# Attention's output kept with dimensions on partitions, and reciprocal sums transposed in its place

### What does this kernel compute?

```python
qkv = einsum('bsd,dhf->bshf', x, w_qkv) + b_qkv          # then rotary q and k
scores = q @ k.T / sqrt(192) + alibi                      # per head, causal mask
attn = softmax(scores) @ v
x = layernorm(x + einsum('bshd,hdm->bsm', attn, w_out) + b_out)
h = silu(lin(x, w1)) * lin(x, w2)                         # 256 -> 1024
h = gelu(lin(h, h1)); h = gelu(lin(h, h2))                # 1024 -> 1024, twice
out = layernorm(x + lin(h, w3))                           # 1024 -> 256
```

### Which lines change?

In `attention` the reciprocal of the row sums is written 64 columns wide for each head, transposed on TensorE into the PSUM bank of the product with V, copied by ScalarE, and multiplied into the product, which stays with dimensions on partitions. The entries of the output leave the ring of three banks. Attention's scratch in DRAM has the layout of the output product's left operand, so `feed_forward` loads it into `at_lo` and splits it there, without transposes. x has a buffer of its own, `x_next`, loaded one chunk ahead; the next chunk's attention output is loaded and split before the end of a chunk; the up product runs six tiles of its first half of tokens ahead of the second half.

```diff
-ENTRIES = []
-for _t in range(NT):
-    for _h in range(2):
-        ENTRIES += [(_t, _h, _g) for _g in range(len(turn_groups(_t)))]
-    if _t:
-        ENTRIES.append((_t - 1, 2, 0))
-ENTRIES.append((NT - 1, 2, 0))
+ENTRIES = [(_t, _h, _g) for _t in range(NT) for _h in range(2) for _g in range(len(turn_groups(_t)))]
...
-            def copy_o(n, t):
-                act.wait_ge(pv_done, n * NT + t + 1)
-                act.activation(o_sb[:, t % 2, :], ps_v[:, t % 2, :], ACT.Copy).then_inc(o_copied, 1)
+            def copy_inverse(n, t):
+                act.wait_ge(inv_turned, n * NT + t + 1)
+                act.activation(inv_wide[:, t % 2, :], ps_v[:, t % 2, 1, :], ACT.Copy).then_inc(inv_copied, 1)
...
                         evacuate(n, t, 1)
+                        if t:
+                            copy_inverse(n, t - 1)
...
             def invert(n, t):
+
                 dve.wait_ge(exped, n * 2 * NT + 2 * t + 2)
-                dve.reciprocal(row_inv[:, t, :], row_sum[:, t, :]).then_inc(inverted, 1)
+                if t >= 2:
+                    dve.wait_ge(inv_turned, n * NT + t - 1)
+                dve.reciprocal(inv_rows[:, t % 2, :, :],
+                               row_sum[:, t, :].rearrange("p (h a) -> p h a", a=1).to_broadcast([P, 2, DH])) \
+                    .then_inc(inverted, 1)
 
             def norm(n, t):
-                e = (t, 2, 0)
-                dve.wait_ge(inverted, n * NT + t + 1)
+                dve.wait_ge(pv_done, n * NT + t + 1)
+                dve.wait_ge(inv_copied, n * NT + t + 1)
                 dve.wait_ge(stored[t % 4], n * (NT // 4 * 16) + (t // 4 + 1) * 16)
...
+                dve.tensor_tensor(o_turned[:, t % 4, :], ps_v[:, t % 2, 0, :], inv_wide[:, t % 2, :], ALU.mult) \
+                    .then_inc(normed, 1)
...
-                        if t >= 2:
-                            norm(n, t - 2)
                         if ahead:
                             add_bias(n, t + 2, 0)
...
                             reduce_piece(n, PIECE_STEP.index(t))
+                        if t:
+                            norm(n, t - 1)
                         invert(n, t)
-                    norm(n, NT - 2)
...
+                    if t:
+
+                        pe.wait_ge(normed, n * NT + t)
                 for k in keys:
...
-            def turn_o(n, t):
-                e = (t, 2, 0)
-                ring_wait(n, e)
-                pe.wait_ge(o_copied, n * NT + t + 1)
-                pe.transpose(ps_t[:, bank(e), 0:P], o_sb[:, t % 2, :], ident[:]).then_inc(turned, 1)
+            def turn_inverse(n, t):
+                pe.wait_ge(inverted, n * NT + t + 1)
+                pe.transpose(ps_v[:, t % 2, 1, :], inv_rows[:, t % 2, :, :].rearrange("p h d -> p (h d)"), ident[:]) \
+                    .then_inc(inv_turned, 1)
...
+                        if t:
+                            turn_inverse(n, t - 1)
                         turn(n, t, 1)
-                        if t:
-                            turn_o(n, t - 1)
...
+OPENING = 6
+TURN_AT = 4
+UP_ORDER = [(m, h) for h in range(HALVES) for m in range(OPENING)] + \
+    [(m, h) for h in range(HALVES) for m in range(OPENING, MT)]
...
+        x_next = sb("x_next", [P, TT, DM])
...
+                    if s == SLAB_HID and not last:
+                        sp.wait_ge(x_added, c * TT + 2 * TT)
+                        hold(sp, sp_passed)
+                        load_x(c + 1)
+                    if s == SLAB_DOWN - 1 and not last:
+
+                        load_attn(sp, c + 1, 0)
                     load_slab(s + SLOTS)
+                    if s == SLAB_DOWN - 1 and not last:
+                        load_attn(sp, c + 1, 1)
...
+            def attn_high(c, half):
+                for j in range(4):
+                    if j % 2 == 0:
+                        act.wait_ge(attn_loaded[2 * half + j // 2], c * 16 + 16)
+                    ks = slice(j * PIECE_K, (j + 1) * PIECE_K)
+                    act.activation(at_hi[:, half, ks, :], at_lo[:, half, ks, :].bitcast(F32), ACT.Copy) \
+                        .then_inc(attn_hi_ready, 1)
...
+            def attn_low(c, half):
+                for j in range(4):
+                    dve.wait_ge(attn_hi_ready, c * 8 + half * 4 + j + 1)
+                    ks = slice(j * PIECE_K, (j + 1) * PIECE_K)
+                    dve.tensor_tensor(at_lo[:, half, ks, :], at_lo[:, half, ks, :].bitcast(F32),
+                                      at_hi[:, half, ks, :].bitcast(F32), ALU.subtract).then_inc(attn_lo_ready, 1)
...
                     moments_of(g)
+                    with dve.If(c < CHUNKS - 1):
+                        attn_low(c + 1, g)
                     normalize(1, g, out_ready)
...
-                turn_attn(0)
-                turn_attn(1)
                 pe.wait_ge(*wait_loaded(c, 0))
                 pe.wait_ge(*wait_loaded(c, 1))
                 for t in range(TT):
-                    if t + 2 < TT:
-                        turn_attn(t + 2)
-
-                    pe.wait_ge(attn_lo_ready, c * 2 * TT + 2 * t + 2)
+                    if t % 2 == 0:
+
+                        pe.wait_ge(acc_read, c * TT + t + 2)
                     for half in range(2):
-                        rows_out(t, half, half, at_hi, at_lo, True)
+                        if t % HT == 0:
+                            pe.wait_ge(attn_lo_ready, c * 8 + t // HT * 4 + 2 * half + 2)
+                        rows_out(t, half, half, at_hi, at_lo, attn_tile, True)
...
```

More of the change, by code:

```diff
@@ L64, in turn_groups, with same_bank @@
     return [(k, min(4, t + 1 - k)) for k in range(0, t + 1, 4)]
-ENTRIES = []
-for _t in range(NT):
-    for _h in range(2):
-        ENTRIES += [(_t, _h, _g) for _g in range(len(turn_groups(_t)))]
-    if _t:
-        ENTRIES.append((_t - 1, 2, 0))
-ENTRIES.append((NT - 1, 2, 0))
+ENTRIES = [(_t, _h, _g) for _t in range(NT) for _h in range(2) for _g in range(len(turn_groups(_t)))]
 PLACE = {e: i for i, e in enumerate(ENTRIES)}
 N_ENTRIES = len(ENTRIES)
+def same_bank(i):
+    if i >= RING:
+        return i - RING, False
+    return next(j for j in reversed(range(N_ENTRIES)) if j % RING == i), True
 def by_act(e):
     t, h, g = e
-    if h == 2:
-        return False
     if t >= NT - 2:
@@ L456, in attention @@
         pt = sb("pt", [P, 2, 2, NT, P])
-        o_sb = sb("o_sb", [P, 2, P])
-        o_nat = sb("o_nat", [P, 4, 2 * DH])
+        inv_rows = sb("inv_rows", [P, 2, 2, DH])
+        inv_wide = sb("inv_wide", [P, 2, P])
+        o_turned = sb("o_turned", [P, 4, P])
         ident = sb("ident", [P, P])
@@ L485, in attention @@
         pv_done = sem("pv_done")
-        o_copied = sem("o_copied")
         inverted = sem("inverted")
+        inv_turned = sem("inv_turned")
+        inv_copied = sem("inv_copied")
+        normed = sem("normed")
         stored = [sem(f"stored_{i}") for i in range(4)]
@@ L557, in _ @@
                                     load_piece(it, u, r + 1)
-                            wait_evacuated(sp, n, (t, 2, 0))
+                            sp.wait_ge(normed, n * NT + t + 1)
                             hold(sp, sp_passed)
-                            dst = attn_dram[b * NT + t, :, bass.ds(g * 4 + u * 2, 2), :]
-                            sp.dma_start(dst, o_nat[:, t % 4, :].rearrange("p (h d) -> p h d", h=2)) \
+                            half, tile = divmod(t % TT, TT // 2)
+                            cols = bass.ds((2 * g + u) * BANK + tile * P, P)
+                            sp.dma_start(attn_dram[b * (NT // TT) + t // TT, half, :, cols], o_turned[:, t % 4, :]) \
                                 .then_inc(stored[t % 4], 16)
@@ L767, in ring_wait @@
             def ring_wait(n, e):
[L768 to L772, removed]
+                i, in_pair_before = same_bank(PLACE[e])
+                wait_evacuated(pe, n - 1 if in_pair_before else n, ENTRIES[i])
             def turn(n, t, head):
@@ L880, in feed_forward @@
         rows_with_lo = sb("rows_with_lo", [1, 1], I32)
-        attn = hb_lo[:].bitcast(F32)
-        at_hi, at_lo = hb_hi, ha_lo
+        at_hi, at_lo = (x[:].rearrange("p k t -> p (k t)").rearrange("p (h k t) -> p h k t", h=HALVES, k=MT)
+                        for x in (hb_hi, hb_lo))
+        attn = hb_lo[:].rearrange("p k t -> p (k t)").bitcast(F32)
+        QUARTER = MT // 2 * BANK
+        PIECE_K = MT // 4
         ps_m = ctx.enter_context(nc.psum_tensor("ps_m", [P, 4, BANK], F32))
@@ L896, in feed_forward @@
         x_biased = sem("x_biased")
-        attn_loaded = [sem(f"attn_loaded_{i}") for i in range(TT // 2)]
-        attn_turned = sem("attn_turned")
+        x_added = sem("x_added")
+        attn_loaded = [sem(f"attn_loaded_{i}") for i in range(4)]
         attn_hi_ready = sem("attn_hi_ready")
@@ L901, in feed_forward @@
         acc_done = sem("acc_done")
+        acc_read = sem("acc_read")
         step_done = sem("step_done")
@@ L926, in feed_forward, with load_attn @@
```

(115 more changed lines are left out.)

51 lines of the change are left out of this document (17 added, 34 removed).

### What did one profiled run look like?

How to read it: one execution, slowest core, us unless ns; L and a number is a source line. 1 busy time by engine, 2 the same in 40 slices (tenths; PEclk the granted TensorE clock), 3 DMA queues, 4 the chain that set the end, 5 groups by cost and what they waited for, 6 DMA issues and landing times. The chain is left out here.

```text
span 2979.2 us, 64863 instructions
## 1 busy us (share of the span) xinstructions
PE 2717.1 (91%) x22514; PEld 2213.6 (74%) x22514; DVE 1614.3 (54%) x3601; ACT 1422.8 (48%) x2637; POOL 787.7 (26%) x817
## 2 busy tenths in 40 slices
PE   5999499999999999999899899899699899899898
PEld 4888377777777777777776777777588878888787
DVE  6888266566566566566566566566351441532523
ACT  2000366566566566556556556556343243243342
POOL 3676422422422422432432422432300000000000
PEclk9999799999999999999999999999899999999999
DMA  4777312112112212202202212202334444444444
GB/s 145 232 221 205 137 38 79 65 37 80 65 37 80 71 31 79 75 28 79 76 27 79 72 30 79 76 27 79 144 114 142 170 142 143 169 142 167 145 142 155
DMA packets 147974, 305.77 MB, mean 103 GB/s; under 512 B 20660, under 2 KB 63412, under 8 KB 141112
## 3 DMA queue, kind: packets, MB, share of 16 engines
q1 hardware_dynamic: 129592, 267.09, 26.0%
q10 hardware_dynamic: 18048, 34.25, 3.7%
HBM read 201.64 MB, written 99.61 MB: 101 GB/s over the span
## 5 line engine op out<-in xcount | busy, mean ns | idle before, releaser
L689 DVE CUSTOM_DVE_ANT_0 rows<-ps_s,bias 128x1024 f32<-128x1024 f32 (+6 forms) x482 | 479.9, 1033 | 335.3 <-PE ps_s L763 335.3
L633 ACT ACTIVATE rows<-rows,row_min 128x256 f32<-128x256 f32 (+14 forms) x480 | 600.0, 1253 | 26.6 <-issue 17.7
L641 ACT ACTIVATE pt<-ps_t 128x512 f32<-128x512 f32 (+3 forms) x800 | 402.8, 537 | 417.9 <-PE ps_t L781 416.3
L781 PE MATMUL ps_t<-ident,rows 128*128 128x128 f32 x4320 | 575.6, 281 | 3.8
L801 PE MATMUL ps_v<-pt,v 128*64 128x128 f32 x8704 | 564.3, 278 | 9.0 <-DVE pt L699 8.6
L801 PEld LDWEIGHTS ps_v<-pt,v 128*64 128x64 f32 x8704 | 469.9, 137 | 116.4 <-issue 83.8
L781 PEld LDWEIGHTS ps_t<-ident,rows 128*128 128x128 f32 x4320 | 467.8, 141 | 89.7 <-issue 63.8
L699 DVE COPY pt<-ps_t 128x512 f32<-128x512 f32 (+2 forms) x480 | 280.1, 600 | 236.6 <-PE ps_t L781 231.2
L763 PE MATMUL ps_s<-k_hi,q_hi 64*128 64x512 f32 (+2 forms) x1284 | 283.7, 438 | 132.3 <-DVE row_min L689 77.3
L763 PEld LDWEIGHTS ps_s<-k_hi,q_hi 64*128 64x128 f32 x1284 | 123.9, 189 | 215.3 <-DVE row_min L689 115.3
L689 DVE CUSTOM_DVE_ANT_0 rows<-ps_s,bias,row_min 128x128 f32<-128x128 f32 (+7 forms) x256 | 199.7, 816 | 130.9 <-PE ps_s L763 130.9
(11 more groups left out here) (111 smaller groups left out, 4030.4 us busy)
## 6 DMA issues: line engine op xcount, KB each, us to landing
slab_hi<-slab_scratch SPq DMA_DIRECT2D x100, 512.0 KB, 3.6
slab_lo<-slab_scratch SPq DMA_DIRECT2D x100, 512.0 KB, 4.5
qk_scratch<-turned_qk SPq DMA_DIRECT2D x272, 64.0 KB, 2.2
qk_scratch<-turned_qk ACTq DMA_DIRECT2D x272, 64.0 KB, 2.4
q_raw<-qk_scratch SPq DMA_DIRECT2D x17, 1024.0 KB, 5.7
k_raw<-qk_scratch SPq DMA_DIRECT2D x17, 1024.0 KB, 7.5
v<-v_scratch SPq DMA_DIRECT2D x17, 1024.0 KB, 9.9
v_scratch<-v_rows SPq DMA_DIRECT2D x16, 1024.0 KB, 4.6
```

Source lines behind the costliest of these rows:

```text
L633: act.activation(r, r, ACT.Exp, bias=row_min[:, t, head, last:last + 1], scale=-1.0, accum_out=row_sum[:, t, head:head + 1]).then_inc(expe ...
L641: act.activation(pt[:, t % 2, head, k0:k0 + k, :], ps_t[:, bank(e), 0:k * P].rearrange("p (k c) -> p k c", k=k), ACT.Copy).then_inc(out_by ...
L689: dve.tensor_tensor_reduce(rows_of(t)[:, head, k0:k0 + w], ps_s[:, head, 0:w], bias[:, head, off:off + w], 1.0, row_min[:, t, head, c - 1: ...
L781: last = pe.transpose(ps_t[:, bank(e), j * P:(j + 1) * P], rows_of(t)[:, head, (k0 + j) * P:(k0 + j + 1) * P], ident[:])
```

### How long did it take before?

| | us |
|---|---|
| time, median of 3 runs (lowest to highest) | 2983.18 (2983.03 to 2983.58) |
| the profiled execution: its time / its span | 2981.18 / 2979.2 |
| busy over the span: TensorE / VectorE / ScalarE / GpSimd | 2717.1 / 1614.3 / 1422.8 / 787.7 |
| busy from 400 to 2050 us (attention, 1650 us): TensorE / VectorE / ScalarE | 1532.45 / 987.60 / 1003.56 |
| busy from 2356 to 2564 us (one chunk, 208 us): TensorE / VectorE / ScalarE | 198.22 / 78.09 / 77.78 |

### What did the forecast say?

TensorE was taken to bound the feed-forward stage: 53 us gained there, 45 us lost net in attention, 8 us gained in sum. As VectorE's delay might hide better, the likeliest time was put at 2968 us, between 2922 and 3020.

### Faster or slower?

Faster: a run takes 1.5% less time than it did.

The changed kernel takes 2938.81 us (2936.93 to 2940.69, 4 runs) against 2983.11 us: a ratio of 0.9852, 95% interval 0.9835 to 0.9869. That is 44 us faster, three times the 15 us that were forecast. The profiled execution took 2940.69 us, its span is 2938.9 us.

What follows compares the result with a forecast made beforehand.

Steps and rivals of the forecast that it cites:

- 53 us won in the feed-forward stage: Output product and feed-forward stage, where TensorE sets the time: about 53 us gained from transposes, boundaries and up product, less the opening.
- The loss in attention, 45 us: Attention: 59 us charged for the reciprocal's delay and the product's new wait, about 14 us gained at the ring; 45 us net.
- a slower reciprocal and a new wait: Attention: VectorE's delay of the next bias, plus the product with V waiting for scaling; 3.7 us per pair, 16 pairs, 59 us.
- The reciprocal: VectorE in attention: 2 to 128 columns, 1.2 to 1.5 us each, 256 times, some 300 us more, most of it hidden.
- The new wait of the product with V: Attention: the product with V now waits for the previous tile's scaling; priced within the 3.7 us per pair.
- The ring: Attention: TensorE stops waiting for the ring ahead of the output's transpose, worth about 14 us.
- The transposes, priced at 28 us: Output product: 256 transposes of attention's output go, 39.5 us busy, about 28 us on TensorE's path.
- The boundaries, 15 us expected of the new order: Three chunk boundaries: 25 us of TensorE idle from a shared buffer and splits waiting for VectorE; 10 us left there.
- The up product, 15 us expected: Feed-forward: of 12.6 us waited ahead of the up product, and slow matmuls behind it, some 15 us go.
- The opening, 5 us lost: Start of the feed-forward stage: it waits for all of the attention output, 5 us lost.
- The strongest case for a slower kernel: Attention: VectorE limits most steps, each pair loses 6 us or more, time ends near 3025 us; slower had chance 0.32.

### Why the time moved, and where the prediction was wrong

The main cause: the feed-forward stage became 37 us shorter (849.5 to 812.2 us in the traces), while attention, which was to lose 45 us to a wide reciprocal, came out even (it ended 3 us earlier). Four parts make up the 37 us:

- 256 transposes left TensorE's path: some 18 us. With as many put back alone the kernel took 2954.0 us, 18 us of the 44 us back.
- The new order at the three boundaries between chunks: some 12 to 14 us. The boundaries took 113.3 us before and 98.8 us in the run with the transposes put back.
- The new order of the up product (the first product of the feed-forward layers): 13 us. With the old order alone the kernel took 2947.2 us, and its part of the stage 682.9 us as before (682.3), not 669.4.
- The opening of the stage, which now waits for all loads before its first product: 8 us lost. It took 44.2 us before and 52.0 us in the run with the transposes put back; without them it takes 46.1.

The direction was right, but the gain is three times the one forecast. The forecast was a small difference of two large terms, 53 us won in the feed-forward stage and 45 us lost in attention. The second was wrong by 48 us or more, and the first, of which 37 us came, hid a third of that.

- **The loss in attention, 45 us: this is the step that failed.** The prediction charged 59 us for a slower reciprocal and a new wait, and took 14 us off for the ring of PSUM banks that the output no longer passes. In the traces projection and attention end 3 us earlier, 8 at most. Measured one by one, the charge was about 30 us and the ring 21 us.
  - *The reciprocal.* It was sized at 1.2 to 1.5 us from two points, 2 and 4 columns, 21 ns apart. It takes 943 ns: (943 - 156) / 126 = 6.2 ns per column. Only 0.79 us per tile were added. In the tiles with 1024 keys or more (133 of 238 in the window) that is less than the 0.97 us that VectorE had idle ahead of the first bias (128.4 us over 133 pairs of instructions). That idle time fell to 2.7 us, VectorE's waits for scores of all shapes from 432 to 208 us, about what the reciprocal added (187 us), and TensorE's waits for the bias rose only from 63 to 72 us (400 to 2050 us). With the reciprocal written for one column of each head instead of 64 the kernel took 2926.6 us, so 200 us of work cost 10 us. The Trainium skill ("VectorE: DVE Perf Modes", section "First, the fixed hardware budget") says that the reciprocal runs as an iterative divide with a repeat count of 8. The trace is in line with that (943 ns against 286 for the product of the same 128 columns); the page gives no time.
  - *The new wait of the product with V.* It is real: 50 us in 60 waits, 0.84 us each. With ScalarE's copy and VectorE's product moved ahead of the second head's copies the kernel took 2915.2 us, so their place cost about 20 us. Part of such delays may cost nothing: at the end of a pair of heads TensorE then waits less for GpSimd's split of the next keys, 25.6 us before and 15.2 us after. That reading was not tested.
  - *The ring.* It was priced by the waits of one matmul, 14.8 us. With an entry put back into the ring (on the kernel that took 2915.2 us) attention took 21 us more. Most of it does not show at that matmul: the weight loads of the transposes sat idle 25 us longer, most of it listed as "issue", time in which the engine waited for nothing that the profile shows.
- **The transposes, priced at 28 us:** worth 18. Without them TensorE arrives earlier at places where it then waits: ahead of the up product 6.4 us instead of 2.9, and 3.9 us behind the boundaries.
- **The boundaries, 15 us expected of the new order:** near the right size, some 12 to 14 us, but not for the reason given. The prediction read the 36.5 us ahead of the transposes as 11 us of opening load and 25 us of waits at boundaries for a shared buffer and VectorE's splits; the row says 15.0 us of load, 9.2 us for VectorE's split and 12.3 us of "issue". With TensorE's loop over the chunks written out, and every wait left in place, the 17.2 us of waits that the changed kernel has there vanish and the kernel takes 2910.3 us: they are waits for instructions behind the jump at the end of that loop. The kernel before has the same loop and a packet of instructions inside each of its three 4.1 us waits; it was not run with the loop written out. What the change took from the path is the wait for VectorE's split, which came 5.4 us of "issue" after its last normalized row, probably VectorE's own jump; that was not tried alone.
- **The up product, 15 us expected:** it gave 13. Half of the wait went (12.6 to 6.4 us), and slow matmuls behind it with it.
- **The opening, 5 us lost:** near the right size, 8. TensorE's wait for the first loads grew from 15.0 to 22.7 us.

The strongest case for a slower kernel, VectorE as the limit in most steps and 6 us lost per pair of heads, did not come about: VectorE is busy 1208 us of 1700 in attention (1023 before), TensorE 1558. By the prediction's own terms 6 us per pair give 3012 us; the 3025 us named for that case need 6.8.

What stays open: the parts of attention do not add up to its 3 to 8 us (21 won, 10 and 20 lost), since each was measured beside the others, the entry put back is not quite the old one, and traces of the same attention code ended up to 5 us apart.

### What carries over to other kernels?

Work added to an engine that waits in every step can hide in that wait: here 0.79 us per step went into 0.97 us of idle time, and 200 us of work cost 10 us. Compare the added time with the idle time in front of the next dependent instruction, and charge the difference, not a share. A forecast that is a small difference of large terms needs each term measured where it can be, above all a duration taken from two short operations. And when the wait ahead of a loop's first instruction stays while what it is said to wait for changes, look at the loop itself, and at the instruction packets in the DMA view.

### What was not expected of the hardware?

- The jump at the end of TensorE's chunk loop cost about 26 us in three boundaries of the changed kernel: 4.4 us ahead of the first matmul, 1.3 us more some 20 matmuls later, and then matmuls at the granted clock of 0.50 (0.21 us from one start to the next instead of 0.12). The DMA engines were busy 89 to 99% of the 10 us around the first wait. A 16 KB packet of TensorE's instructions ends 1.9 us ahead of the first matmul at each boundary. The Trainium skill ("Runtime: NRT & Kernel Launch", section "Instruction fetch mechanics") says that "Branching breaks sequential prefetch", so that the target of a taken jump, where it is not at hand, has to be fetched by DMA before the engine goes on; the packets and the run with the loop written out (2910.3 us instead of 2938.8) agree.
- This cost is not constant: the same stage paid 2.6 us in one kernel and 12.2 us in another for the second of these waits, though only attention's code differed, 10 us in all. In the first TensorE ran 4.0 us from its first matmul on before it stopped again (at two boundaries of three), in the second 1.0 us. That a block of instructions ends sooner behind the loop's start there is a guess.
- The view of waits put 13.3 us down to VectorE's read of the accumulators. At the first boundary that read ended at 2344.0 us and the matmul began at 2344.89 us, but the matmul needed only the first two tiles, read by 2331.5 us, and splits that ended at 2339.9 us.
